# Where base, x and bias are added, and how many buffers weights and raw tiles have, in a gated MLP on eight cores

## What was changed

- `z_add` and its stores leave the up stage. In the down stage, `pre(hw)` on VectorE adds x and bias to each reloaded z tile ahead of that block's evictions; x (`xr`) and bias (`bu`) have one buffer each, loaded by ScalarE's queue.
- Raw tiles have four buffers instead of two, and are loaded three ahead.
- Down weights use three slots, and are consumed one item (four inner tiles) a step instead of two; `zb`, `xr` and `bu` lie in the old slots 3 to 5.

```diff
-        _s = (SLOT[J_D - 1] + 1 + _j - J_D) % 4
+        _s = (_j - J_D) % 3
...
# SyncE
-            for j in range(NZ0 + 8):
-                zx_load(j)
...
-                if raw and 1 <= it < NRAW - 1:
-                    raw_load(it + 1)
-                if not raw:
-                    for j in range(zn(it - NRAW - 1) + 8, zn(it - NRAW) + 8):
-                        if j < NO * NM:
-                            zx_load(j)
+                if raw and 1 <= it < NRAW - 3:
+                    raw_load(it + 3)
...
# TensorE
             for hw in range(NO):
-                for s in range(0, len(DSUBS), 2):
-                    pair = DSUBS[s:s + 2]
-                    wts = [next_item() for _ in pair]
+                for k0, nk in DSUBS:
+                    wt = next_item()
                     for m in range(NM):
-                        for wt, (k0, nk) in zip(wts, pair):
-                            for kk in range(nk):
+                        for kk in range(nk):
...
# ScalarE
-            for j in range(NZ0):
-                zu_store(j)
-            for i in range(IT - NRAW):
-                for j in range(zn(i - 1), zn(i)):
-                    zu_store(j)
-                if i < NRAW:
-                    scalar.wait_ge(vRM, i + 1)
-                    scalar.dma_start(out=pt_h[i, :, :], in_=rw[i % 2][:, :]
-                                     ).then_inc(dSP[i % 2], 16)
+            for r in range(NRAW):
+                scalar.wait_ge(vRM, r + 1)
+                scalar.dma_start(out=pt_h[r, :, :], in_=rw[r % 4][:, :]
+                                 ).then_inc(dSP[r % 4], 16)
...
             for j in range(NO * NM):
                 hw, m = divmod(j, NM)
+                if m == 0:
+                    if hw > 0:
+                        scalar.wait_ge(vZA, j)
+                    scalar.dma_start(out=bu[:, :], in_=bb_h[:, hw * 512:(hw + 1) * 512]
+                                     ).then_inc(dBL, 16)
+                if j > 0:
+                    scalar.wait_ge(vXA, j)
+                scalar.dma_start(out=xr[:, :],
+                                 in_=x_h[m * 128:(m + 1) * 128, hw * 512:(hw + 1) * 512]
+                                 ).then_inc(dXL, 16)
                 if hw > 0:
                     scalar.wait_ge(dY[m], 16 * hw)
                 scalar.dma_start(out=zb[m][:, :], in_=z_h[m, hw, :, :]
...
# VectorE
-            for j in range(NZ0):
-                z_add(j)
...
-                for j in range(zn(i - 1), zn(i)):
-                    z_add(j)
...
+            def pre(hw):
+                vector.wait_ge(dBL, 16 * (hw + 1))
+                for m in range(NM):
+                    vector.wait_ge(dXL, 16 * (hw * NM + m + 1))
+                    vector.wait_ge(dZL[m], 16 * (hw + 1))
+                    vector.tensor_tensor(out=zb[m][:, :], in0=zb[m][:, :], in1=xr[:, :],
+                                         op=OP.add).then_inc(vXA, 1)
+                    vector.wait_ge(vXA, hw * NM + m + 1)
+                    vector.tensor_tensor(out=zb[m][:, :], in0=zb[m][:, :], in1=bu[:, :],
+                                         op=OP.add).then_inc(vZA, 1)
+
+            pre(0)
+            for hw in range(NO):
+                vector.wait_ge(vZA, (hw + 1) * NM)
+                for m in range(NM):
+                    vector.wait_ge(pD, hw * NM + m + 1)
+                    vector.tensor_tensor(out=zb[m][:, :], in0=ps[m][:, :],
+                                         in1=zb[m][:, :], op=OP.add).then_inc(vEP, 1)
+                if hw + 1 < NO:
+                    pre(hw + 1)
```

More of the change, by code:

```diff
@@ L82 @@
     _last[_s] = _j
-assert SLOT[J_D - 1] < 4
-NZ0 = 22
+assert SLOT[J_D - 1] == 2
 MORD = [0, 2, 1, 4, 3, 6, 7, 5]
 RELOAD = {0: 2, 2: 4, 1: 5, 4: 6, 3: 7}
-def zn(i):
-    n = NO * NM - NZ0
-    return min(NO * NM, NZ0 + (n * (i + 1) + 29) // 30) if i >= 0 else NZ0
 def own(t):
@@ L182, in build_program @@
     mst = [at(f"mst{i}", S0 + 102400 + 2048 * i, TOK, F16) for i in range(4)]
[L183 to L187, removed]
+    rw = [at(f"rw{i}", S0 + 110592 + 2048 * i, TOK, F16) for i in range(4)]
     pTx = at("pTx", 0, 32 * TOK, F16)
@@ L191, in build_program @@
     zb = ([at(f"zb{i}", S0 + 110592 + 2048 * i, 512, F32) for i in range(4)]
-          + [at(f"zb{i + 4}", WR0 + 16384 + 2048 * i, 512, F32) for i in range(4)])
+          + [at(f"zb{i + 4}", WR0 + 12288 + 2048 * i, 512, F32) for i in range(4)])
+    xr = at("xr", WR0 + 20480, 512, F32)
+    bu = at("bu", WR0 + 22528, 512, F32)
     def p_tile(it):
@@ L228, in build_program @@
         dRS = [sem(f"dRS{i}") for i in range(3)]
-        dRW = [sem("dRW0"), sem("dRW1")]
-        dSP = [sem("dSP0"), sem("dSP1")]
+        dRW = [sem(f"dRW{i}") for i in range(4)]
+        dSP = [sem(f"dSP{i}") for i in range(4)]
         dPT = [sem(f"dPT{i}") for i in range(5)]
[L232 to L235, removed]
+        dXL = sem("dXL")
+        dBL = sem("dBL")
         dZL = [sem(f"dZL{i}") for i in range(8)]
@@ L257, in build_program @@
         vRM = sem("vRM")
+        vXA = sem("vXA")
         vZA = sem("vZA")
@@ L321, in mst_load @@
                     in_=ms_h[:, it * 128:(it + 1) * 128]).then_inc(dMST[n % 4], 16)
[L323 to L337, removed]
             def raw_load(r):
[L340 to L343, removed]
+                if r >= 4:
+                    sync.wait_ge(dSP[r % 4], 16 * (r // 4))
+                sync.dma_start(out=rw[r % 4][:, :], in_=pt_h[r, :, :]
+                               ).then_inc(dRW[r % 4], 16)
             for n in range(4):
                 mst_load(n)
-            for j in range(NZ0 + 8):
-                zx_load(j)
             for i in range(3):
                 sync.wait_ge(dRS[i], 16 * (NRAW // 3))
-            raw_load(0)
-            raw_load(1)
+            for i in range(4):
+                raw_load(i)
             for n, (it, raw) in enumerate(MSEQ):
@@ L359, in _ @@
                     mst_load(n + 4)
-                if raw and 1 <= it < NRAW - 1:
-                    raw_load(it + 1)
-                if not raw:
-                    for j in range(zn(it - NRAW - 1) + 8, zn(it - NRAW) + 8):
-                        if j < NO * NM:
-                            zx_load(j)
-            sync.wait_ge(dSP[0], 16 * (NRAW // 2))
-            sync.wait_ge(dSP[1], 16 * (NRAW // 2))
+                if raw and 1 <= it < NRAW - 3:
+                    raw_load(it + 3)
+            for i in range(4):
+                sync.wait_ge(dSP[i], 16 * (NRAW // 4))
             sync.wait_ge(pU, 2 * IT)
@@ new lines, in _ @@
+                        for kk in range(nk):
+                            pos = k0 + kk
+                            it = DORDER[pos]
+                            if pos == 0:
+                                if hw > 0:
+                                    tensor.wait_ge(vEP, (hw - 1) * NM + m + 1)
+                                elif m == 0:
+                                    tensor.wait_ge(vU, 2 * (IT - NRAW))
+                            if hw == 0 and m == 0 and pos >= NRES and (pos - NRES) % 8 == 0:
+                                tensor.wait_ge(dPT[(pos - NRES) // 8], 16)
+                            tile, o = p_tile(it)
+                            ins = mm(ps[m][:, :],
+                                     tile[:, o + m * 128:o + (m + 1) * 128],
+                                     wt[:, kk * 512:(kk + 1) * 512],
+                                     pos == 0, pos == IT - 1)
@@ L518, in _ @@
+                        if k0 + nk == IT:
                             ins.then_inc(pD, 1)
-                    done[0] += len(pair)
+                    done[0] += 1
             assert nj[0] == NITEM
@@ L644, in _ @@
                                  ).then_inc(dRS[it % 3], 16)
[L646 to L650, removed]
-            for j in range(NZ0):
-                zu_store(j)
-            for i in range(IT - NRAW):
-                for j in range(zn(i - 1), zn(i)):
-                    zu_store(j)
-                if i < NRAW:
-                    scalar.wait_ge(vRM, i + 1)
-                    scalar.dma_start(out=pt_h[i, :, :], in_=rw[i % 2][:, :]
-                                     ).then_inc(dSP[i % 2], 16)
+            for r in range(NRAW):
+                scalar.wait_ge(vRM, r + 1)
+                scalar.dma_start(out=pt_h[r, :, :], in_=rw[r % 4][:, :]
+                                 ).then_inc(dSP[r % 4], 16)
             scalar.wait_ge(pU, 2 * IT)
             scalar.wait_ge(vU, 2 * (IT - NRAW))
[L665 to L668, removed]
+            for i in range(4):
+                scalar.wait_ge(dSP[i], 16 * (NRAW // 4))
             for j in range(NO * NM):
                 hw, m = divmod(j, NM)
+                if m == 0:
+                    if hw > 0:
+                        scalar.wait_ge(vZA, j)
[6 more added lines that the diff above has]
+                                 ).then_inc(dXL, 16)
                 if hw > 0:
@@ L888, in _ @@
                 if raw:
```

(7 more changed lines are left out.)

## The program it belongs to

```python
xn = layernorm(x)                                   # x: 8192 tokens x 4096
s = silu(xn @ w_gate.T)                             # 11008 wide
s[the 5504 smallest |s| of each token] = 0
p = s * (xn @ w_up.T)
w = normalised, thresholded softmax of 8 experts
h = xn @ A_w.T                                      # 8 experts x rank 16
moe = 2 * sum over experts of w * (h @ B_w.T)
y = x + p @ w_down.T + (xn @ W_base.T + b_base) + moe
```

## Where the time went without the edit

| | |
|---|---|
| time, median of 3 runs | 4382.79 us (4351.52 to 4858.1) |
| the profiled execution: time / span | 4349.19 us / 4347.1 us |
| TensorE busy (PE) | 4087.8 us, 94% |
| VectorE busy (DVE) | 1083.2 us, 25% |
| ScalarE busy (ACT) | 705.4 us, 16% |
| DMA | 587.86 MB, 135 GB/s |
| chain that ended last | PE 59%, DVE 19%, DMA 16%, SPq 5% |

### One profiled run, no edit

The page is one execution under the profiler, slowest core; times in us unless marked ns, Lnnn a source line. Parts: engine busy times, 40 slices in busy tenths (PEclk is TensorE's granted clock), DMA queues, the critical chain, the costliest instruction groups (busy, mean ns, idle before and its releaser), DMA issues.

```text
span 4347.1 us, 44819 instructions; the slowest of 8 cores (4271.1 to 4347.1 us)
## 1 busy us (share of the span) xinstructions
PE 4087.8 (94%) x18752; PEld 1842.9 (42%) x18752; DVE 1083.2 (25%) x966; ACT 705.4 (16%) x637; POOL 332.2 (8%) x601
## 2 busy tenths in 40 slices
PE   2999999999999999999996887789999999999999
PEld 0444444444454444444442333334444444444444
DVE  3200000000008797989933121211000000000000
ACT  0100000000013766699400000000000000000000
POOL 1000000000000101001000000000000000000000
PEclk8999999999999999999997998899999999999999
DMA  9655566655568667778689999997465535554554
GB/s 218 140 91 95 96 96 96 93 94 95 95 100 196 167 138 187 180 175 192 130 175 251 198 204 161 180 147 134 86 169 116 114 72 119 114 105 78 114 114 85
DMA packets 317590, 587.86 MB, mean 135 GB/s; under 512 B 145872, under 2 KB 169424, under 8 KB 313296
## 3 DMA queue, kind: packets, MB, share of 16 engines
q0 software_dynamic: 85856, 306.30, 44.3%
q1 hardware_dynamic: 168176, 186.94, 19.1%
q10 hardware_dynamic: 63360, 91.78, 6.2%
HBM read 745.69 MB, written 114.29 MB: 198 GB/s over the span
## 4 chain that ended last, share of the span: by engine, by line
PE 59%; DVE 19%; DMA 16%; SPq 5%; issue 1%; DVEq 0%; POOL 0%; ACT 0%; ACTq 0%; POOLq 0%
PE q L425 59%; DVE junkD L799 11%; DMA rw<-pt_scr 7%; DVE junkD L796 3%; SPq L319 3%; DMA z_scr<-zu 2%; DMA sel<-s_scr 2%; DMA wst<-wdF 1%; DMA xT<-xn 1%; DMA xu<-x 1%; DVE msk L831 1%; SPq L277 1%; DMA ms_scr<-msk 1%; SPq L329 1%; DVE sel L827 0%
## 5 line engine op out<-in xcount | busy, mean ns | idle before, releaser
L425 PE MATMUL q<-wst,xT 128*128 128x512 f16 (+1 forms) x7264 | 1582.9, 380 | 108.8 <-DMA xT<-xn 90.6
L425 PE MATMUL q<-xT,wst 128*128 128x512 f16 x5504 | 1221.2, 385 | 136.3 <-DVE pT L901 136.1
L425 PEld LDWEIGHTS q<-wst,xT 128*128 128x128 f16 x7264 | 713.4, 98 | 965.7 <-issue 130.3
L425 PEld LDWEIGHTS q<-xT,wst 128*128 128x128 f16 x5504 | 543.8, 99 | 813.5 <-issue 184.1
L425 PE MATMUL q<-wst,pT 128*128 128x512 f16 x3200 | 704.2, 380 | 11.0 <-DMA wst<-wdF 9.7
L425 PEld LDWEIGHTS q<-wst,pT 128*128 128x128 f16 x3200 | 313.1, 98 | 392.6 <-issue 19.0
L799 DVE SCALAR_TENSOR_TENSOR junkD<-sel,mid,junkD 128x5504 f16<-128x5504 f16 x80 | 476.1, 5952 | 9.0 <-DVE junkD L796 0.9
L573 ACT ACTIVATE junkA<-sel,mid 128x5504 int8<-128x5504 f16 x96 | 468.7, 4882 | 45.7 <-issue 21.8
L425 PE MATMUL q<-wst,pTx 128*128 128x512 f16 x2048 | 461.6, 379 | 0.0
L912 DVE TENSOR_TENSOR zb<-q,zb 128x512 f32<-128x512 f32 x64 | 44.3, 692 | 1158.3 <-PE q L425 1158.3
L425 PEld LDWEIGHTS q<-wst,pTx 128*128 128x128 f16 x2048 | 200.4, 98 | 241.6
(11 more groups left out here) (67 smaller groups left out, 630.5 us busy)
## 6 DMA issues: line engine op xcount, KB each, us to landing
wst<-wuF POOLq DMA_DIRECT2D x172, 512.0 KB, 9.4
wst<-wdF POOLq DMA_DIRECT2D x168, 512.0 KB, 6.9
wst<-wgF POOLq DMA_DIRECT2D x155, 512.0 KB, 8.8
wst<-wbF POOLq DMA_DIRECT2D x64, 512.0 KB, 8.9
sel<-s_scr SPq DMA_DIRECT2D x8, 2752.0 KB, 25.2
msk<-s_scr SPq DMA_DIRECT2D x8, 2752.0 KB, 25.3
ms_scr<-msk SPq DMA_DIRECT2D x8, 2752.0 KB, 13.2
s_scr<-stg ACTq DMA_DIRECT2D x168, 128.0 KB, 3.5
```

The source lines that it names most:

```text
L425: ins = tensor.matmul(out, lhsT, rhs, start=start, stop=stop)
```

## Measured

New time over old: 0.9637, so faster.

The changed kernel takes 4212.76 us (median of 4 runs, 4188.03 to 4864.49). The ratio to the kernel before is 0.9637, 95% interval 0.958 to 0.9694. The ratio leaves out runs in which the cores of a die (half of the eight) ran at a lower granted clock (two of the four of before, one of the four of the changed kernel), so it is not the quotient of the medians. A second measurement of the same kernel gave 0.9692 (0.9654 to 0.9731).

The account below looks back on a forecast made before the run. TensorE was taken to set the pace nearly everywhere, except while waiting for VectorE's copies at the up projection's end. Waits -118, clock -30 and costs +15 gave -133 us from a typical 4365: 4235 us, range 4185 to 4310.

Parts of the forecast that it names:

- 118 us of waits: End of the up projection: TensorE's 137.5 us of waiting for VectorE's copies into pT falls to about 20 us.
- 30 us of clock: Up stage's waiting stretch: matmuls at 0.232 us, 7% over 0.215, return some 30 us of 500 busy us.
- 15 us lost: Cost entered as +15 us in the sum; only evictions closer together at the end, about 5 us, are named.
- the wrong step: Up stage: VectorE stands 458.2 us waiting for raw tiles; removing the adds and four raw buffers take this out.
- The DMA term: Up stage: removing the adds' transfers, about 31 MB or 18 share points, cuts a raw step from 17.9 to 15 us.
- 20 us of waits: Up stage: TensorE's waiting left over, with steps a little over its 13.8 us and VectorE starting about 40 us ahead.
- hidden as forecast: Down projection: x loads and two adds per accumulator, some 60 us in series, hide behind about 148 us per output block.
- The other side: Late weight loads at block boundaries and mask loads keeping up steps at 18 us: no gain, 4400 us; no separate chance.

## Afterwards

### Why the time was forecast about right and parts of the account were not

**The main cause.** The kernel became faster, 0.9637 of the time before, because the transfers of the base, x and bias adds left the up stage, where the DMA engines and SyncE's queue were backed up. They delayed the raw tiles and the transposed mask tiles that VectorE's copies need, and TensorE waited for those copies (`pT`). With only these transfers put back into the changed kernel (42 loads of z, 42 of x, 42 stores; no add, no late start, no wait for an add) it took 0.9968 (0.9918 to 1.0018) of the time before, and a core's TensorE waited 65.9 to 138.0 us for `pT` instead of 1.3 on six cores of eight. Like is compared with like at four raw buffers, which the changed kernel has: the kernel before with four took 1.0109, the changed one 0.9692 in its second measurement, and these transfers are 2.8 of the 4.2 points between them. The adds' place ahead of the first mask product seems a smaller part: with 24 of them and their transfers put back there the time was 0.9761 (0.9596 to 0.9925), and TensorE's longest wait was 27 to 47 us a core.

**The sum.** Forecast were 118 us of waits and 30 us of clock gained, and 15 us lost: 133 us, to 4235 us. Measured were 4212.76 us and ratios of 0.9637 and 0.9692, which are 158 and 134 us of 4361, the median of the runs of before that the second ratio uses. That the sum came so near is partly luck. The slowest cores of the two profiled executions are 131.2 us apart, but by other terms: their waits for `pT` fell by 85.1 us (137.5 to 52.4) instead of 118, the busy time of the up matmuls by 22.1 (1221.2 to 1199.1) instead of 30, and no cost of 15 us came. On core 4, which no longer waits, the span fell from 4326.0 to 4156.3 us, 169.7 us: the waits for `pT` from 122.9 to 1.3, those for down weights from 13.8 to 0, and a wait of 5.3 us for ScalarE's raw copies to 0, and the busy time of the up matmuls from 1218.1 to 1188.1. The 30 us of clock were right on such a core: in the waiting stretch the granted clock was 0.83 to 0.95 of full (2.4 GHz, the upper level), and without the gaps it was 1.00 throughout. The figures that the prediction took them from (78.29/338 us a matmul against 260/1207, 7.5% of 500 us) make 38 us, though; and for 10 of its 15 us of cost it gave no reason.

**What held VectorE: the wrong step.** The prediction read the 458.2 us that VectorE waited for raw tiles as what held it, and named four raw buffers as part of the remedy. This step failed: the buffers are a cost. With two buffers put back in the changed kernel it took 0.9546 (0.9464 to 0.9629), faster than the changed kernel's 0.9692 (0.9654 to 0.9731) in its second measurement; the first, 0.9637 (0.958 to 0.9694), overlaps, but no run behind either took under 4188 us, and none with two buffers over 4184. With four buffers alone in the kernel before it took 1.0109 (1.006 to 1.0157): VectorE's waits for `rw` fell to 17.5 us and those for mask tiles came to 571.1. The wait named the tile that came last, not the thing that was short: room on the DMA engines and in SyncE's queue, as the 0.9968 with the transfers put back shows.

**The DMA term: mis-sized.** From the DMA time of a step (one raw tile and one tile out of PSUM) the prediction took only the removed transfers' own time, priced as ScalarE's stores: 18 points of a share of 110, 17.9 x 0.92/1.10 = 15 us. So it left 20 us of waits, a number that it didn't work out. On six of eight cores a step took TensorE's 13.8 us, and 1.3 us of waiting were left; on core 4, at a DMA share of 0.86, that is about 11.9 us of DMA time a step against 17.9 x 1.10 = 19.7 before. The transfers' own time is an estimated 3.2 of these 7.8 us; the two transposes of a step are 4.2 more, since by estimate each took 3.8 us of the engines before and 1.7 after. A share above 1 held queueing besides work. Two cores did stay backed up and waited 26.3 and 52.4 us, and the slowest core sets the time: there the 20 us were too few, and elsewhere too many.

**The down stage: hidden as forecast, and no loss.** The prediction hid the adds and the extra x loads behind the matmuls, and added 15 us for the stage. They do hide: its 5504 matmuls run as one piece of 1188.12 us. The 15 us of cost did not come. Waits for down weights fell from 5.7 to 17.7 us a core to at most 0.5, and three weight slots with one item a step, alone in the kernel before, ended them too, with a time of 0.9999 (0.9966 to 1.0032), so they are worth less than can be measured here. From the last matmul to the end it is 4.9 us instead of 3.2.

**The other side did not happen.** The prediction's way to no gain was late weight loads at the down blocks' boundaries and transposed mask loads that hold an up step at 18 us. Weight loads were not late (at most 0.5 us a core). The transposed loads did hold the up stage up, but only on two cores of eight in one execution and on four in another.

What stays open: why some cores of the changed kernel back up and others don't, with the same program. Whether the loads of z and x delay the mask tiles by filling the DMA engines or by standing ahead of them in SyncE's queue was not separated: moving them to another queue wasn't tried. Whether SyncE's waits for the adds' stores cost anything beside the transfers wasn't tried by itself; with those waits gone and the transfers there, most of the loss was there.

### What to carry to other kernels

When a stage's DMA engines show a share above 1, and an engine on the chain waits for a tile that they load, look for transfers that can move to a stage with room, before adding buffers: here the change with the move gave 3 to 4%, and deeper buffering alone cost 1%. The share by itself is no loss: with two raw buffers a core at 1.22 kept TensorE busy throughout. Don't take only the removed transfers' own time off a share above 1, since here the share fell by more; compare the GB/s, the time of one transfer in a calm stretch, and how long its issue holds the queue. The tile named in the longest wait is a symptom until an experiment that gives that tile another buffer moves the time.

### What the runs showed that was not expected

- A backed-up stretch can move less at a higher share: 97 GB/s at 1.26 on one core, 154 GB/s at 0.86 on another, same kernel and window. TensorE waited in such stretches on two of eight cores in one execution and on four in another.
- The issue of a transposed load can hold SyncE's queue longer than the load's usual transfer: a median 3.4 us and up to 24.2 on a backed-up core, 1.2 us and at most 5.8 on a calm one, where the load landed in 8.6.
- Transfers started on one queue slow those of another. The Trainium skill's page "DMA: Bandwidth & Descriptors", section "Issuing engines are not separate DMA queues", says that transfers of all issuing engines interleave on the same 16 engines; the run with z and x loads and extra stores put back on SyncE's and ScalarE's queues agrees, the up weights of GpSimd's queue landing in 13.6 us against 7.0. The transposed mask loads landed in 15.6 us against 8.6 there, but share SyncE's queue with the z and x loads.
- Raw tiles loaded three ahead, instead of one, made the landing of up weights slower in the kernel before, 16.7 us against 12.0.
